# Convolution chunks that begin in even steps, one step earlier, in a fractional Fourier and convolution kernel

## The diff under test

`CONV` is 60 instead of 61. Every operation of every chunk, of all four batches, is done one step earlier, and so in a step of the other parity; `LAST`, which hangs on `CONV`, is 189 instead of 190. Folds stay in even steps and the normalising of pairs in odd ones.

```diff
     MIX = C + 6
     STAT2 = MIX + NU // 2
-    CONV = STAT2 + 7
+    CONV = STAT2 + 6
 
     ALONE = (B - 1) * NU
     FIRST, LAST = -10, CONV + 2 * B * NCHUNK + 1
```

## The computation

```python
def _frft_1d(x, a):
    ...
    y = jnp.fft.ifft(jnp.fft.fft(x * c1, axis=-1) * c2, axis=-1)
    y = y * c1 / jnp.sqrt(jnp.abs(sin_a) + 1e-12)
    return jnp.fft.fftshift(y, axes=-1)

Y = _frft2d(Xc, alpha, alpha)
out = jnp.concatenate([jnp.abs(Y), jnp.angle(Y) / PI], axis=1)
out = jnp.einsum('oc,bchw->bohw', w, out)
...
x = x + _L0_conv_ref(_gn(x), L0_conv_alpha, L0_conv_w)
x = x + _L1_conv_ref(_gn(x), L1_conv_weight)      # 5x5, reflect padding
```

## Baseline

| | before |
|---|---|
| median of 3 runs | 1886.77 us (1885.92 to 1888.38) |
| the profiled execution | 1886.26 us, span 1884.3 us, mean granted clock 0.969 |
| PE busy | 1704.8 us, 90% |
| DVE busy | 1376.0 us, 73% |
| POOL busy | 1362.7 us, 72% |
| ACT busy | 1296.9 us, 69% |
| chain that ended last | PE 57%, DVE 20%, ACT 8%, POOL 8%, issue 7% |

### Profiler output for the unedited kernel

How to read it: one execution, slowest core, us unless ns; L and a number is a source line. 1 busy time by engine, 2 the same in 40 slices (tenths; PEclk the granted TensorE clock), 3 DMA queues, 4 the chain that set the end, 5 groups by cost and what they waited for, 6 DMA issues and landing times.

```text
span 1884.3 us, 25145 instructions
## 1 busy us (share of the span) xinstructions
PE 1704.8 (90%) x8352; PEld 867.2 (46%) x8352; DVE 1376.0 (73%) x2025; ACT 1296.9 (69%) x1768; POOL 1362.7 (72%) x1062
## 2 busy tenths in 40 slices
PE   2989989888886699999999898999999899999998
PEld 1434434354453355455555454555555444444443
DVE  7677777888888899787889999687888754443111
ACT  1588888887676788777678888677778882224442
POOL 1477777777766899777778999777788994336653
PEclk8999999999998899999999999999999999999999
DMA  3122222378752335677743336677732359964332
GB/s 113 34 90 88 91 90 90 120 251 276 258 193 83 95 118 202 236 244 248 254 142 114 118 118 219 220 248 259 248 120 82 108 171 362 336 232 132 116 117 84
DMA packets 225488, 316.57 MB, mean 168 GB/s; under 512 B 17776, under 2 KB 159312, under 8 KB 225360
## 3 DMA queue, kind: packets, MB, share of 16 engines
q1 hardware_dynamic: 225360, 314.96, 49.1%
HBM read 179.77 MB, written 134.74 MB: 167 GB/s over the span
## 4 chain that ended last, share of the span: by engine, by line
PE 57%; DVE 20%; ACT 8%; POOL 8%; issue 7%; DMA 0%; ACTq 0%; SPq 0%; DVEq 0%
PE psum L965 26%; PE psum L910 12%; PE psum L921 9%; PE psum L944 8%; ACT L472 2%; DVE Z L700 2%; DVE trf L706 2%; DVE pol L725 2%; ACT Z L447 2%; DVE fold L695 2%; DVE fold L696 2%; DVE bst L544 2%; ACT sq L461 1%; POOL conv_in L347 1%; POOL pol L359 1%
## 5 line engine op out<-in xcount | busy, mean ns | idle before, releaser
L965 PE MATMUL psum<-conv_in,convw 128*128 128x512 f16 x2880 | 642.0, 379 | 7.9 <-DVE outs L748 5.5
L965 PEld LDWEIGHTS psum<-conv_in,convw 128*128 128x128 f16 x2880 | 277.5, 97 | 367.3 <-issue 35.4
L921 PE MATMUL psum<-Grow,split 128*128 128x512 f16 x1536 | 378.2, 399 | 51.0 <-DVE Z L700 43.4
L944 PE MATMUL psum<-Gcol,Z 128*128 128x254 f16 (+1 forms) x2208 | 278.3, 273 | 4.7 <-issue 4.7
L910 PE MATMUL psum<-arena,mixw 128*128 128x512 f32 x512 | 249.4, 616 | 34.1 <-issue 34.1
L491 ACT ACTIVATE outs<-psum,gn 128x512 f32<-128x512 f32 x128 | 99.6, 778 | 257.9 <-PE psum L965 187.4
L347 POOL TENSOR_TENSOR conv_in<-x1t,conv_in 128x1560 f16<-128x1560 f32 x64 | 205.6, 3212 | 84.4 <-ACT conv_in L485 84.4
L921 PEld LDWEIGHTS psum<-Grow,split 128*128 128x128 f16 x1536 | 153.6, 104 | 244.7 <-issue 92.0
L363 POOL TENSOR_TENSOR sq<-sq,pol 128x512 f32<-128x512 f32 x128 | 173.4, 1354 | 125.7 <-ACT sq L468 125.6
L461 ACT ACTIVATE sq<-trf 128x512 f32<-128x512 f32 x256 | 147.2, 623 | 149.9 <-DVE trf L713 97.1
L944 PEld LDWEIGHTS psum<-Gcol,Z 128*128 128x128 f16 x2208 | 215.6, 98 | 70.4 <-issue 37.4
(11 more groups left out here) (158 smaller groups left out, 2407.3 us busy)
## 6 DMA issues: line engine op xcount, KB each, us to landing
pol_dram<-pol SPq DMA_DIRECT2D x128, 512.0 KB, 2.9
arena<-pol_dram SPq DMA_DIRECT2D x128, 512.0 KB, 5.5
x1t<-x_dram SPq DMA_DIRECT2D x64, 640.0 KB, 4.7
raw<-x SPq DMA_DIRECT2D x64, 512.0 KB, 4.3
arena<-x SPq DMA_DIRECT2D x128, 256.0 KB, 5.3
x_dram<-arena SPq DMA_DIRECT2D x256, 128.0 KB, 2.8
out<-outs SPq DMA_DIRECT2D x256, 128.0 KB, 2.4
Zmid<-Z SPq DMA_DIRECT2D x184, 2.0 KB
```

The lines of the kernel that those rows point to most:

```text
L921: ins = T.matmul(psum[:, f, :], split[:, k, xt, f, c, kb, :], Grow[:, gt, kb].rearrange("p i r -> p (i r)"), start=(kb, xt, gt) == terms[0 ...
L944: ins = T.matmul(dst, Z[:, m % 2, f, zt, ri, P * j:P * j + P], Gcol[:, gt, c0:c0 + 2 * w], start=(ri, zt, gt) == terms[0], stop=f == 1 and ...
L965: ins = T.matmul(psum[:, 5 + n, :], convw[:, b % 2, wt, (0, 2, 1)[n], kx, :], conv_in[:, k % 2, xt, blocks, 4 - kx:4 - kx + W], start=(kx, ...
```

## Forecast, written ahead of the run

Where the change acts, TensorE was taken as nearly the limit. The terms summed as 1886.8 - 3 - 5 + 1, or 1880 us, expected between 1868 and 1890; faster by over 0.2% with 0.62, slower with 0.18.

## Timing with the edit

Change in run time: +0.59%.

| | before | after |
|---|---|---|
| median | 1887.32 us | 1898.76 us |
| ratio | | 1.0059 (1.0048 to 1.0070) |
| span of the profiled execution | 1884.3 us | 1896.9 us |
| VectorE busy | 1376.0 us | 1353.5 us |

The change costs 11.4 us, against a forecast of 7 us gained.

The account below looks back on a forecast made before the run.

Parts of the forecast that it names:

- One half-chunk moves into idle time: 3 us off: A half-chunk of convolution (5.14 us) moves from the tail into a transform-only step, mostly into TensorE idle time: 3 us off.
- The fold no longer meets the low half of conv_in: 5 us off, beside 1 us of load: Stages without mixing: POOL's low half falls in steps without fold, the middle bank's addition comes earlier; TensorE waits shrink 5 us.
- the net 4 us: Stages without mixing: 5 us off for shorter TensorE waits, against 1 us on for VectorE's load.
- The forecast's 16 us of waits: TensorE's waits for Z and the middle bank over the stages without mixing, about 16 us; a third was taken off.
- the step of 11.90 us with a fold: A step where transforms and convolution run without mixing, 11.90 us with a fold; the next took 10.42 us.
- Against it stands VectorE's own load: pad, addition and fold in one step ...; I put 1 us on.: VectorE does pad, addition and fold in one step, about 1.5 us that was in the other step: 1 us on.
- The strongest way to slower: the cast of conv_in behind a cast that waits for the fold.: ScalarE's cast makes the chunk 1 us late in some 17 step pairs without mixing: about 1900 us; held less likely.

## Afterwards

### Why the prediction was wrong

The kernel became 11.4 us slower (ratio 1.0059, 1.0048 to 1.0070), where 7 us of gain was forecast. The main cause: in even steps that hold a transform, a mix and a convolution, VectorE now does the addition of the middle bank (1.3 us) ahead of the fold, of Z and of the first mixed addition, in order; TensorE's second mix of the step uses the same PSUM bank and waits for that addition. Without the first steps of each stage, TensorE's waits at the mix rose from 4.1 to 9.5 us in the first of the two and from 4.1 to 9.6 us in the second, and the stages together became 15.5 us longer. With only that addition moved behind the first mixed addition, in just those steps, the changed kernel took 1882.55 us, 16.2 us less and 0.41% under the kernel before. With 1.2 us of foreign VectorE work put ahead of the fold in the kernel before, that kernel took 1902.98 us.

Point by point:

- **"One half-chunk moves into idle time: 3 us off."** Right in direction; the size is near, but not firm. From channel 127 to the end the kernel won 3.9 us, and the stage in which the convolution begins lost 1.5 us: 2.4 us won. In the two kernels that differ from the changed one in the mixing steps alone, these two stages came to 0.8 and 0.9 us won, and in the kernel before with foreign VectorE work, which is the kernel before in these stages, to 0.6 us, so one execution does not fix the size. With the convolution two steps later than in the changed kernel the last stage grew by 11.3 us and the other shrank by 3.8 us, or 3.75 us for each half-chunk.
- **"The fold no longer meets the low half of conv_in: 5 us off, beside 1 us of load."** Right for the fold, not for VectorE as a whole. From 640 to 1520 us the three operations of the fold were busy for 157.3 us before and 93.7 us after (33 folds each), 64 us less. But the signed angle (L725) rose from 51.9 to 75.0 us there, and in all VectorE was busy only 22.5 us less. Where transform and convolution run alone, the new order came to 3.5 us won (0.6 and 2.9). The kernel with foreign work, which in these stages is the kernel before, took 1.4 us less than it in the second, so 2.1 to 3.5 us, near the net 4 us. TensorE's waits shrank from 8.7 to 6.4 us in the second of these stages; in the first they came to 15.5 us before and to between 13.1 and 16.6 us in the four kernels of the new order. The forecast's 16 us of waits had left out 8.0 us for Z and the middle bank from 982 to 1174 us; and the step of 11.90 us with a fold, which it set against one of 10.42 us, was in part long by the clock: 12 of its matmuls took 4.44 us where others took 2.75, at a granted clock of 0.50 from 1487 to 1489 us.
- **"Against it stands VectorE's own load: pad, addition and fold in one step ...; I put 1 us on."** This is the step that failed. The load was seen and priced as throughput, and only in the stages without mixing. The mixing stages were not priced at all. There it lies in a chain within one step, from fold to first mixed addition to second mix, which in the kernel before already made TensorE wait 1.36 us in one step out of four, and in the one looked at of the steps between ended 0.54 us ahead of the mix. With the addition in it the waits became 0.76 and 2.16 us in every even step by turns. The term was +15.5 us, not +1. A wait that is there already does not tell by itself that there is no slack: with foreign VectorE work of 1.22 us in the kernel before, the steps that had waited 1.36 us kept 1.36 us, since the fold's copy stood behind a GpSimd operation anyway, and the steps that had not waited now waited 1.63 us.
- **"The strongest way to slower: the cast of conv_in behind a cast that waits for the fold."** The wrong way. It needed the stages without mixing to grow, and they shrank. Moving the VectorE addition alone, with ScalarE's order kept, took the loss away.
- **What lies ahead of the change.** Of the 12.6 us between the two profiled spans, 3.0 us come before channel 54, where no moved operation has run. 0.4 us of it is the start of channel 0. About 2.2 us is the step of channel 38: the first mix waits for its load in both kernels (4.03 and 4.14 us), and the matmuls behind it ran slow for longer after the change. Of the three other kernels with the convolution on even steps, the one with the addition behind Z did not have it (566.5 us to channel 54, before 565.9), and the other two did (569.1 and 567.9 us); the kernel before with foreign VectorE work did not (565.7). No moved operation runs there, so I take it for chance of the single execution; that was not tested by itself.

The clock's part can be read too. Where TensorE waited for the mixed addition, the granted clock fell behind some waits: behind 2.16 us of waiting it was 0.68 and 0.65 in the stretches from 822 to 827 us, a mean between its full level of 2.4 GHz and the lower of 1.2 GHz. Four steps with such a fall took 60.4 us, without it 58.7 us, so 1.7 us a time. The changed kernel shows it twice in the first mixing stage and once in the second, 5.1 of the 15.5 us. The Trainium skill, "TensorE: Matmul & The Clock Gate", section "What's actually happening", says that the throttled state is the default and that the engine's activity releases it; the trace agrees, as this fall follows idle time, and the clock is at 1.00 again from 827 us, behind 3.00 us of TensorE work without a gap (824 to 827 us).

The fold's gain agrees with the Trainium skill as well, "SBUF — State Buffer", section "SBUF: two separate sides": a VectorE operation with two SBUF inputs, or in a two-port mode, and a GpSimd operation exclude each other for a whole instruction (with two SBUF inputs, only where the GpSimd operation reads SBUF). In the kernel before, GpSimd's low half ran from 809.16 to 812.31 us, and the fold's copy of 8 columns, begun at 809.71, lasted 2.63 us, to just that end; the shortest copies of the same form took 0.10 us.

### What to carry to other kernels

When an operation moves to another step, follow every engine's in-order queue in that step, stage by stage, up to whatever another engine waits for in the same step, however idle the engine looks on average. Ask there what the chain itself waits for: work put ahead of an operation that is held up anyway cost nothing here, and the same work in the next such step cost 1.63 us of waiting. Price such a term in the tightest stage, not in the one where the gain is expected. Work that nobody waits for in the step can stand behind what a neighbour needs: here that order, with the early start kept, was the one form that beat the kernel before.

### What was not expected of the hardware

An idle gap of TensorE of about the same length brought the granted clock down in one step (matmuls of 2.96 and 5.66 us after a wait of 2.16 us) and not in another (1.95 and 4.94 us after 2.18 us); why is not shown. The copy of 8 columns in the fold took between 0.10 and 2.64 us in one kernel, depending on what GpSimd was doing. And 64 us less of it in the folds left VectorE only 22.5 us less busy, as other operations, the signed angle first, took longer in their new company; the stages without mixing moved by 3.5 us at most.
